# Regrouping the input transfers of an attention and expert-MLP layer, and moving three small steps

**Profiler page.** The page is one execution under the profiler, slowest core; times in us unless marked ns, Lnnn a source line. Parts: engine busy times, 40 slices in busy tenths (PEclk is TensorE's granted clock), DMA queues, the critical chain, the costliest instruction groups (busy, mean ns, idle before and its releaser), DMA issues.

```text
span 83.7 us, 1310 instructions
## 1 busy us (share of the span) xinstructions
PE 78.8 (94%) x443; PEld 63.4 (76%) x443; DVE 59.0 (70%) x186; ACT 35.6 (43%) x76; POOL 21.1 (25%) x28
## 2 busy tenths in 40 slices
PE   5999799999999999999999999999999999999940
PEld 5988576686797858868887678869877588699930
DVE  0198798999699879983799869906994099178040
ACT  6005858913920486627202596327004851190000
POOL 2050609139910451060001730230003300600000
PEclk9999999999999999999999999999999999999999
DMA  0698997000000000030000000030000000300003
GB/s 20 178 222 319 330 396 321 4 4 0 8 0 0 0 0 0 0 125 12 0 0 0 0 0 0 0 125 0 0 4 8 0 0 0 125 0 0 0 8 117
DMA packets 1878, 4.87 MB, mean 58 GB/s; under 512 B 208, under 2 KB 720, under 8 KB 1744
## 3 DMA queue, kind: packets, MB, share of 16 engines
q1 hardware_dynamic: 1728, 4.52, 15.3%
q10 hardware_dynamic: 144, 0.28, 1.3%
HBM read 3.75 MB, written 1.05 MB: 57 GB/s over the span
## 4 chain that ended last, share of the span: by engine, by line
PE 83%; DMA 9%; ACT 2%; DVE 1%; DVEq 1%; issue 0%
PE ps_hid L663 8%; PE ps_hid L665 8%; PE ps_hid L664 8%; PE ps_y L718 7%; PE ps_y L720 7%; PE ps_y L719 7%; DMA w<-in_w 5%; PE ps_hid L693 4%; DMA x<-in_x 4%; PE ps_a L771 2%; PE ps_t L823 2%; PE ps_b L771 2%; PE ps_t L820 2%; PE ps_b L809 2%; PE ps_a L805 2%; PE ps_t L752 2%
## 5 line engine op out<-in xcount | busy, mean ns | idle before, releaser
L439 DVE SCALAR_TENSOR_TENSOR hid_lo<-ps_hid,unit_rest,hid_hi 128x512 fp32r<-128x512 f32 x32 | 22.5, 745 | 10.6 <-ACT hid_hi L352 10.6
L352 ACT ACTIVATE hid_hi<-ps_hid 128x512 fp32r<-128x512 f32 x32 | 16.5, 609 | 6.3 <-PE ps_hid L693 6.3
L663 PE MATMUL ps_hid<-xT_hi,w_hi 128*128 128x512 f32 x28 | 11.5, 411 | 0.2 <-DVE hid_lo L439 0.2
L665 PE MATMUL ps_hid<-xT_hi,w_lo 128*128 128x512 f32 x28 | 11.1, 396 | 0.0
L664 PE MATMUL ps_hid<-xT_lo,w_hi 128*128 128x512 f32 x28 | 11.1, 395 | 0.0
L718 PE MATMUL ps_y<-hid_hi,w_hi 128*128 128x512 f32 x24 | 10.2, 427 | 0.0
L720 PE MATMUL ps_y<-hid_lo,w_hi 128*128 128x512 f32 x24 | 9.5, 396 | 0.0
L719 PE MATMUL ps_y<-hid_hi,w_lo 128*128 128x512 f32 x24 | 9.5, 395 | 0.0
L304 POOL TENSOR_TENSOR sc_lo<-sc,sc_hi 128x512 fp32r<-128x512 f32 x4 | 5.2, 1292 | 13.4 <-ACT sc_hi L379 13.4
L374 ACT ACTIVATE route<-ps_t 128x512 fp32r<-128x512 f32 x3 | 1.8, 600 | 14.1 <-PE ps_t L783 14.1
L281 POOL TENSOR_TENSOR rstd<-var_eps,minus_half 128x4 f32<-128x4 f32 x3 | 3.0, 1009 | 15.2 <-DVE var_eps L454 15.2
(11 more groups left out here) (145 smaller groups left out, 166.2 us busy)
## 6 DMA issues: line engine op xcount, KB each, us to landing
w<-in_w SPq DMA_DIRECT2D x2, 512.0 KB, 4.8
x_byT<-in_xT SPq DMA_DIRECT2D x1, 1024.0 KB, 9.2
x<-in_x SPq DMA_DIRECT2D x1, 768.0 KB, 7.2
outT_d<-outT SPq DMA_DIRECT2D x3, 256.0 KB, 2.5
early<-in_early ACTq DMA_DIRECT2D x1, 273.5 KB, 2.8
x<-in_x SPq DMA_DIRECT2D x1, 256.0 KB, 3.1
outT_d<-outT SPq DMA_DIRECT2D x2, 128.0 KB, 2.1
late<-in_late SPq DMA_DIRECT2D x1, 184.5 KB, 4.5
```

Of the source, the lines that this page charges most:

```text
L352: act.activation(hid_hi[:, b, :], hid_bank(k), ACT.Relu).then_inc(hid_hi_ready, 1)
L439: dve.scalar_tensor_tensor(hid_lo[:, b, :], hid_bank(k), unit_rest[:, b, 0:1].bitcast(F32), hid_hi[:, b, :].bitcast(F32), ALU.max, ALU.sub ...
L663: pe.matmul(acc, w1_hi[:, w], cols(xT_hi, g), start=True, stop=False)
L665: pe.matmul(acc, w1_lo[:, w], cols(xT_hi, g), start=False, stop=False)
```

**Timings so far.**

| quantity | value |
|---|---|
| time, median of three runs | 85.2 us (85.0 to 85.3) |
| time of the profiled execution | 85.54 us |
| span of the profiled execution | 83.7 us |
| TensorE (PE) busy | 78.8 us, 94% of the span |
| VectorE (DVE) busy | 59.0 us, 70% |
| ScalarE (ACT) busy | 35.6 us, 43% |
| GpSimd (POOL) busy | 21.1 us, 25% |
| granted TensorE clock | 1.0 of full speed over the whole span |
| DMA | 4.87 MB, mean 58 GB/s |
| chain that ended last | PE 83%, DMA 9%, ACT 2%, DVE 1% |

**Reference program.**

```python
xn  = layernorm(x)
qkv = xn @ W_qkv.T + b_qkv                      # q, k, v: 128 values each
M   = where(i >= j, 0.99 ** (i - j), 0)
att = ((q @ k.T) / sqrt(128) * M) @ v           # no softmax
idx = argmax(xn @ router_w.T + router_b)        # one of 32 experts for each token
h   = relu(xn @ w1[idx] + b1[idx])              # 32 hidden units
ffn = relu(h @ w2[idx] + b2[idx])
out = x + att + ffn
```

**Patch.** Seven input transfers besides the transposed x become four. The first x and the old `early` arrive as one transfer with rows of 1,059 values (4.2 KB) on SyncE's queue. The first four blocks of w1 and the old `late` arrive as a second one, which ScalarE issues where it issued `early`. The other four blocks of w1 and all of w2 are the third; the mask and the other x are the fourth. The code that reads them takes its columns from the new tiles through `x_tile`, `w1_cols` and `w2_cols`. Besides, the eight small products of `rest_product` are cut into two halves of four, the first placed ahead of the hidden blocks 4 and 5 of the first group, and ScalarE evacuates the transposed x of group 1 before it takes the high part of the scores of group 0.

```diff
@@ -101,19 +101,22 @@
             return ctx.enter_context(nc.semaphore(name))
 
 
-        early = sb("early", [P, A_W])
-        late = sb("late", [P, L_W])
-        mask = sb("mask", [P, SEQ])
+
+        first_in = sb("first_in", [P, A_W])
+        second = sb("second", [P, L_W])
+
+        weights = sb("weights", [P, (NB - QUAD) * P + NB * D])
+
+        later = sb("later", [P, SEQ + TOK - GT])
+        mask = later[:, 0:SEQ]
         ident_bf = sb("ident_bf", [P, P], BF16)
-        w1 = sb("w1", [P, E * H])
         w1_hi = sb("w1_hi", [P, E * H], F32R)
         w1_lo = sb("w1_lo", [P, E * H], F32R)
-        w2 = sb("w2", [P, NB * D])
         w2_hi = sb("w2_hi", [P, NB * D], F32R)
         w2_lo = sb("w2_lo", [P, NB * D], F32R)
 
-        row_w = early[:, A_ROW:A_W]
-        row_b = late[:, L_ROW:L_DESC]
+        row_w = first_in[:, A_ROW:A_W]
+        row_b = second[:, L_ROW:L_DESC]
         g_hi = sb("g_hi", [P, D], F32R)
         g_lo = sb("g_lo", [P, D], F32R)
         u_col = sb("u_col", [P, 1])
...
@@ -217,6 +218,22 @@
 
             return t[:, bass.ts(n, GT)]
 
+        def x_tile(n, t):
+
+            if n == 0:
+                return first_in[:, t * P:(t + 1) * P]
+            return later[:, SEQ + (n - 1) * GT + t * P:SEQ + (n - 1) * GT + (t + 1) * P]
+
+        def w1_cols(w):
+
+            if w.stop <= QUAD * P:
+                return second[:, w]
+            return weights[:, w.start - QUAD * P:w.stop - QUAD * P]
+
+        def w2_cols(w):
+
+            return weights[:, (NB - QUAD) * P + w.start:(NB - QUAD) * P + w.stop]
+
         def half(t, h):
 
             return t[:, last * GT + h * GT // 2:last * GT + (h + 1) * GT // 2]
...
@@ -254,14 +271,11 @@
 
         @block.sync
         def _(sp):
-            sp.dma_start(x[:, 0:GT], x_d[:, 0:GT]).then_inc(x0_in, 16)
-
-            sp.wait_ge(x0_in, 16)
-            sp.dma_start(w1[:], w1_d).then_inc(w1_in, 16)
-            sp.dma_start(late[:], late_d).then_inc(late_in, 16)
-            sp.dma_start(w2[:], w2_d).then_inc(w2_in, 16)
-            sp.dma_start(mask[:], mask_d).then_inc(mask_in, 16)
-            sp.dma_start(x[:, GT:], x_d[:, GT:]).then_inc(xrest_in, 16)
+            sp.dma_start(first_in[:], first_d).then_inc(first_landed, 16)
+
+            sp.wait_ge(first_landed, 16)
+            sp.dma_start(weights[:], weights_d).then_inc(weights_in, 16)
+            sp.dma_start(later[:], later_d).then_inc(later_in, 16)
             sp.dma_start(x_byT[:], xT_d).then_inc(xT_in, 16)
             for n in range(last):
                 sp.wait_ge(out_ready, n + 1)
...
@@ -382,7 +396,7 @@
             act.activation(warm[:], ones[:, 0:1], ACT.Relu).then_inc(warm_done, 1)
 
             act.wait_ge(warm_done, 1)
-            act.dma_start(early[:], early_d).then_inc(early_in, 16)
+            act.dma_start(second[:], second_d).then_inc(second_landed, 16)
             act.wait_ge(setup_mm, 1)
             act.activation(row_w[:, D + E:VW], set_up[:, S_W:S_U], ACT.Copy).then_inc(roww_ready, 1)
             act.activation(u_col[:], set_up[:, S_U:S_U + 1], ACT.Copy).then_inc(u_ready, 1)
...
@@ -391,39 +405,36 @@
             act.wait_ge(xT_mm, 1)
             act.activation(xT[0][:, 0:HT, :], xk_first[0], ACT.Copy).then_inc(xT_ready, 1)
             act.activation(xT_hi[:, first(0)], xk_first[0], ACT.Copy).then_inc(xT_hi_ready, 1)
-            act.wait_ge(w1_in, 16)
+            act.wait_ge(second_landed, 16)
             w1_early, w1_rest = slice(0, W1_ENDS[0] * P), slice(W1_ENDS[0] * P, E * H)
-            act.activation(w1_hi[:, w1_early], w1[:, w1_early], ACT.Copy).then_inc(w1_hi_ready, 1)
+            act.activation(w1_hi[:, w1_early], w1_cols(w1_early), ACT.Copy).then_inc(w1_hi_ready, 1)
             act.wait_ge(xT_late_ready, 1)
             act.activation(xT_hi[:, first(1)], xk_first[1], ACT.Copy).then_inc(xT_hi_ready, 1)
             act.wait_ge(setup_mm, 2)
             act.activation(lean_b[:], set_up_late[:, 0:1], ACT.Copy).then_inc(rowb_ready, 1)
-            act.wait_ge(late_in, 16)
-            act.activation(b1_hi[:], late[:, L_B1:L_UNIT], ACT.Copy).then_inc(b1_ready, 1)
-            act.activation(unit_hi[:], late[:, L_UNIT:L_W], ACT.Copy).then_inc(b1_ready, 1)
-            act.activation(b2_parts[:], late[:, L_B2:L_B1], ACT.Copy).then_inc(b2_hi_ready, 1)
-            act.activation(w1_hi[:, w1_rest], w1[:, w1_rest], ACT.Copy).then_inc(w1_hi_ready, 1)
+            act.activation(b1_hi[:], second[:, L_B1:L_UNIT], ACT.Copy).then_inc(b1_ready, 1)
+            act.activation(unit_hi[:], second[:, L_UNIT:L_W], ACT.Copy).then_inc(b1_ready, 1)
+            act.activation(b2_parts[:], second[:, L_B2:L_B1], ACT.Copy).then_inc(b2_hi_ready, 1)
+            act.wait_ge(weights_in, 16)
+            act.activation(w1_hi[:, w1_rest], w1_cols(w1_rest), ACT.Copy).then_inc(w1_hi_ready, 1)
             act.wait_ge(u_ready, 1)
             evacuate_keys(0)
             evacuate_route(0)
-            act.wait_ge(w2_in, 16)
             w2_early, w2_late = slice(0, W2_ENDS[0] * D), slice(W2_ENDS[0] * D, NB * D)
-            act.activation(w2_hi[:, w2_early], w2[:, w2_early], ACT.Copy).then_inc(w2_hi_ready, 1)
+            act.activation(w2_hi[:, w2_early], w2_cols(w2_early), ACT.Copy).then_inc(w2_hi_ready, 1)
             for g in range(NG):
                 n = g + 1
                 for b in range(QUAD):
                     hidden_hi(g, b)
                 if g == 0:
-                    act.activation(w2_hi[:, w2_late], w2[:, w2_late], ACT.Copy).then_inc(w2_hi_ready, 1)
+                    act.activation(w2_hi[:, w2_late], w2_cols(w2_late), ACT.Copy).then_inc(w2_hi_ready, 1)
                     value_hi(0)
                     act.wait_ge(rest_mm, 1)
                     act.activation(rest_out[:], ps_t[:, 0:1], ACT.Copy).then_inc(rest_ready, 1)
                     act.activation(rest_back[:], ps_t[:, 0:1], ACT.Copy, scale=-1.0).then_inc(rest_ready, 1)
-                    scores_hi(0)
                 if g < last:
                     evacuate_x(n)
-                if g > 0:
-                    scores_hi(g)
+                scores_hi(g)
                 for b in range(QUAD, NB):
                     hidden_hi(g, b)
                 if g < last:
...
@@ -572,20 +583,19 @@
                 dve.tensor_tensor(xT_lo[:, first(h)], xk_first[h], xT_hi[:, first(h)].bitcast(F32),
                                   ALU.subtract).then_inc(xT_lo_ready, 1)
 
-            dve.wait_ge(x0_in, 16)
+            dve.wait_ge(first_landed, 16)
             norm_stats_first(0)
             norm_stats_first(1)
             norm_apply(0, range(0, HT))
-            dve.wait_ge(early_in, 16)
-            dve.tensor_tensor(bqk[:], early[:, A_BQ:A_BK], early[:, A_BK:A_K], ALU.mult).then_inc(bqk_ready, 1)
+            dve.tensor_tensor(bqk[:], first_in[:, A_BQ:A_BK], first_in[:, A_BK:A_K], ALU.mult).then_inc(bqk_ready, 1)
             norm_apply(0, range(HT, NT))
-            dve.tensor_copy(ident_bf[:], early[:, A_ID:A_Q]).then_inc(ident_ready, 1)
+            dve.tensor_copy(ident_bf[:], first_in[:, A_ID:A_Q]).then_inc(ident_ready, 1)
             dve.wait_ge(g_hi_ready, 1)
             dve.tensor_tensor(g_lo[:], set_up[:, 0:D], g_hi[:].bitcast(F32), ALU.subtract).then_inc(g_lo_ready, 1)
             dve.wait_ge(xT_mm, 2)
             dve.tensor_copy(xT[0][:, HT:, :], xk_first[1]).then_inc(xT_late_ready, 1)
             split_x_first(0)
-            dve.wait_ge(late_in, 16)
+            dve.wait_ge(second_landed, 16)
             top_logits(0, 0)
             split_x_first(1)
             top_logits(0, 1)
...
@@ -693,15 +702,17 @@
                     pe.matmul(hid_bank(g * NB + q * QUAD + i), gate[rows, q].rearrange("p e h -> p (e h)"),
                               cols(route, g)[rows], start=False, stop=True).then_inc(hid_mm, 1)
 
-            def rest_product():
-
-
-                wait(pe, unit_ready, 1)
-                wait(pe, w2_hi_ready, 2)
-                for b in range(NB):
+            def rest_product(q):
+
+
+                if q == 0:
+                    wait(pe, unit_ready, 1)
+                wait(pe, w2_hi_ready, q + 1)
+                for b in range(q * QUAD, (q + 1) * QUAD):
                     part = pe.matmul(ps_t[:, 0:2], w2_hi[:, b * D:(b + 1) * D], unit_rest[:, b, :],
                                      start=b == 0, stop=b == NB - 1)
-                part.then_inc(rest_mm, 1)
+                if q == 1:
+                    part.then_inc(rest_mm, 1)
 
             def output(g, b):
                 k = g * NB + b
...
@@ -830,10 +841,10 @@
 
             pe.wait_ge(ones_ready, 1)
             keep_warm(WARM)
-            pe.wait_ge(early_in, 16)
-            wq, wk = early[:, A_Q:A_BQ], early[:, A_K:A_ROW]
-            pe.matmul(set_up[:, S_G:S_U], wk, early[:, A_Q:A_BK], start=True, stop=True)
-            pe.matmul(set_up[:, S_U:S_C], wq, early[:, A_BK:A_ROW], start=True, stop=True).then_inc(setup_mm, 1)
+            pe.wait_ge(first_landed, 16)
```

(61 more changed lines are left out.)

**Forecast.** TensorE, almost gapless from about 9.3 us, was taken as the bound, so only that stretch's start and its few gaps count. Sum: 85.2 + 0.1 (head) - 0.2 (small products) = 85.1 us, range 84.5 to 85.8 us.

**Outcome.** Faster: a run takes 0.8% less time than it did.

The changed kernel takes 84.37 us (median of six runs, 84.31 to 84.79) against 85.11 us for the kernel before on the same chip: ratio 0.992, 95% interval 0.9893 to 0.9946. Measured a second time beside its parts, on a chip where the kernel before took 84.91 us, it took 84.41 us: ratio 0.9932, interval 0.9907 to 0.9956. In ratios this is 0.7 and 0.6 us.

A forecast was written before the change was run, and what follows sets the result against it.

The forecast's parts named there:

- the likeliest side: Whole kernel: faster than before, chance 0.40, against 0.31 for within 0.3% and 0.29 for slower.
- 0.1 us lost ahead of TensorE's dense stretch: Kernel head: x landing later, less the vanished wait for first weights, starts TensorE's dense stretch about 0.1 us later.
- 0.2 us won by the small products: Inside the dense stretch: four of eight small products fill TensorE's 0.19 us wait for the first free hidden bank, -0.2 us.
- nothing from ScalarE's order: Inside the dense stretch: ScalarE taking x before the scores gives TensorE next to nothing, since it hardly waits there.
- +0.8 us for a later landing of x: Kernel head: x, sharing a 529.5 KB transfer, lands at 4.6 us, 0.8 us later, moving the chain behind it.
- -0.74 us for the wait for the first weights: Kernel head: ScalarE's 0.74 us wait for the first weights should vanish.
- the reason given for the wait to vanish: Kernel head: the weights' first half is issued some 1.5 us earlier, with the small inputs, so the 0.74 us wait vanishes.
- the remaining inputs land before they are used: After the first two transfers: the other inputs land before use; no time was put on this.
- The forecast's way to the slower side: Kernel head: queues share DMA engines, x lands at 5.2 us, chain moves 1.4 us against 0.74 regained; kernel takes 85.7 us.

**Why the prediction missed.**

The forecast was 85.1 us, with 84.5 as its lower bound, and the changed kernel took 84.37 us: faster, as the likeliest side had it, but by more than the range allowed. Its sum had three terms: 0.1 us lost ahead of TensorE's dense stretch, 0.2 us won by the small products, and nothing from ScalarE's order.

The main cause of the measured gain is the term that was put at nothing. In the changed kernel ScalarE copies group 1's transposed x out of PSUM before it takes the high part of group 0's scores; the prediction said that this "gives TensorE next to nothing, since it hardly waits there". With that order alone, the old kernel's stretch from its first product with w1 to its last addition shrank from 70.93 to 70.59 us, and its time fell by a ratio of 0.9974 (0.9951 to 0.9996). With both reorderings it shrank to 70.53 us, the length that it has in the changed kernel, and the ratio was 0.9953 (0.9931 to 0.9975), or 0.40 us. The mechanism: ScalarE waited some 2 us for group 0's scores, which VectorE makes late, and only then evacuated group 1's transposed x, for which TensorE's row products stood in wait. The chain of waits prints 0.05 us of idle time of TensorE there, which fits "hardly waits"; but the starts of two neighbouring products, 20.91 and 21.36 us, were 0.45 us apart instead of the usual 0.23.

The small products, forecast at 0.2 us, were judged in the wrong way. Half of them do fill TensorE's wait for the first free hidden bank. That wait was larger than the 0.19 us of idle time printed: in the old kernel hidden block 4 follows 0.80 us after the start of the products ahead of it (14.54 and 15.34 us), where in the changed one the small products follow after 0.36 us (13.94 and 14.30 us). So they take 0.45 us out of the path up to hidden block 6. But alone the edit gained nothing clear of noise (ratio 0.9991, 0.997 to 1.0012): the row products kept their distance of 12.06 us from the start of the stretch, since ScalarE evacuated x no sooner. With ScalarE's order changed as well, the middle stretch gains only another 0.06 us (70.59 to 70.53). The next wait is then VectorE's: the transposes of group 1's x need the normalised x, which VectorE ends 9.45 us after the start in the changed kernel and 9.46 us in the old one. The time saved on TensorE was turned into waits for ScalarE and VectorE.

For the head the forecast was +0.8 us for a later landing of x and -0.74 us for the wait for the first weights. Both terms were too large, and that their sum is near what the timed runs show is luck. x landed 0.15 us later (4.00 against 3.85 us). Giving back the 0.74 us wait was read from one execution of 85.54 us, slower than the median. In three other executions with the old transfers the wait was 0.51 us, 0.40 us and none, and the dense stretch began at 9.13, 8.80 and 8.66 us; with the regrouped ones it began at 8.65 to 8.79 us in four, and at 9.11 us with the first rows cut in two. So the pair of profiles shows 0.59 us gained in the head (9.30 to 8.71), while the timed runs show little: the regrouped transfers alone, reorderings undone, gave a ratio of 0.9986 (0.9965 to 1.0006).

That the first weights are issued earlier, on ScalarE's queue, was the reason given for the wait to vanish. It is not needed: with the second transfer issued only behind the first landing, the kernel took 84.28 us. The first four blocks and the small inputs, one transfer of 440.5 KB, needed 3.2 us there and were in time. Whether its size, its rows or what runs beside it makes it quicker than the old transfer of 512 KB was not tried.

The prediction also said that the remaining inputs land before they are used. They do not quite: in the changed kernel ScalarE waited 1.19 us for the other four blocks of w1. It cost TensorE nothing, as the middle stretch is 70.53 us with these transfers and with the old ones.

The forecast's way to the slower side, two queues sharing the DMA engines so that x lands at 5.2 us, did not come about. The second transfer ran beside the first without moving it by much: x landed at 4.00 us with it and at 3.94 us without.

A term was missing altogether. From the last addition to the end, every kernel with the old inputs took 5.29 to 5.31 us and every one with the regrouped ones 5.05 to 5.08; the last stores, of 128 KB each, land in 1.9 to 2.0 us instead of 2.1, and the earlier ones of 256 KB in 2.3 instead of 2.5. This 0.2 us is seen in all nine traces. Its cause is open: the old kernel with five input tensors for seven, as many as the changed one has, and its transfers unchanged, had 5.19 us in its one trace, so that the number of tensors may carry half of it; where the tiles lie in SBUF and DRAM differs too, and was not tried by itself.

Together, the profiled pair differs by 0.59 us at the start, 0.40 us in the middle and 0.24 us in the tail, which are the 1.23 us between the runs of 85.54 and 84.31 us cut in three. The medians differ by 0.74 us and, the second time, by 0.50 us; if the middle and the tail count as in the traces, 0.64 us, the start gave 0.1 us the first time and took 0.14 us the second.

**What to carry to other kernels.**

Read a wait of a pipelined engine from the distance between the starts of neighbouring instructions, and not from printed idle time alone; here 0.22 us of wait stood behind 0.05 us of idle. Before a saving on the busiest engine is counted, look for the next thing that it waits for: if that comes from another engine's fixed order, change that order first, and look for the wait behind it. And take a wait for a DMA landing from more than one execution: here it was 0.74, 0.51, 0.40 us and none in four traces, while the stretch behind it varied by 0.03 us at most among kernels with the same order of work.

**What the runs showed that was not expected.**

- In these traces the first transfer costs by its rows more than by its bytes. From issue to landing, 128 rows of 2.0 KB took 3.1 to 3.3 us, with another 273.5 KB moving beside them for part of it, 128 rows of 4.2 KB 3.2 to 3.3 us, and 256 pieces of 2.1 KB, in one trace, 3.6 us. The trace's packet records say the same, from the start of the first to the end of the last: 1.71 to 2.00, 1.84 to 1.97 and 2.22 us. The Trainium skill ("DMA: Bandwidth & Descriptors", section "Anatomy of one DMA") has a fit for transfers issued from GpSimd, 2.0 us and bytes over 436 GB/s, by which the added 273.5 KB would come to an estimated 0.6 us; these transfers, issued from SyncE, cost at most 0.2 us more, and the measurement decides.
- The same 512 KB of first weights, read as half of each row of a tensor twice as wide, landed so late that ScalarE waited 1.60 us for them, and the kernel took 86.12 us. Whether the distance of the rows in DRAM does it, or where the tensors lie, was not tried.
- The stores at the end of the kernel land sooner in every kernel with the regrouped inputs: a tail of 5.05 to 5.08 us against 5.29 to 5.31 us, with the same stores of the same tile. Why is open.
